# Low parts first, quaternion totals one place later, and rewritten edges in a fused FFN, memory, FFN kernel

## What was changed

In the memory, GpSimd no longer runs two halves and their total in a row: each total comes after the next half of another sum. Retrieve halves, bind halves and totals are interleaved. In both FFN stages GpSimd's first block does the low parts before the inverse deviation of the block (1, 1). At the start the load of x is cut in two halves, the weights are loaded and split matrix by matrix, the split of the biases goes from VectorE to GpSimd, TensorE transposes the first block ahead of folding the biases, and VectorE centres the output weights after the first squares. At the passage from the memory to the second FFN stage, the moments of its first two blocks, its first transposes and its first difference lie inside the last memory steps; the inverse deviation of these two blocks is a square root on ScalarE and a reciprocal on VectorE, no longer a power on GpSimd, and the output of the step before the last goes behind the first key product.

```diff
-        def bind_sum(engine, j, b, i):
-            bind_halves(engine, j, b, i)
-            bind_total(engine, j, b, i)
-
-        def bind_halves(engine, j, b, i):
+        def bind_half(engine, j, b, i, h):
 
             s = 2 * j + b
-            engine.wait_ge(bprod_done[i], s + 1)
-            need(engine, bound_done[i], s)
             p = bprod[:, i, :, :]
-            engine.tensor_tensor(quarters(bhalf[:, i, 0, :]), picked(p, BIND_PLUS), picked(p, BIND_MINUS), ALU.subtract)
-            engine.tensor_tensor(quarters(bhalf[:, i, 1, :]), picked(p, BIND_REST[0]), picked(p, BIND_REST[1]),
-                                 ALU.add).then_inc(bhalf_done[i], 1)
+            if h == 0:
+                engine.wait_ge(bprod_done[i], s + 1)
+                need(engine, bound_done[i], s)
+                engine.tensor_tensor(quarters(bhalf[:, i, 0, :]), picked(p, BIND_PLUS), picked(p, BIND_MINUS), ALU.subtract)
+            else:
+                engine.tensor_tensor(quarters(bhalf[:, i, 1, :]), picked(p, BIND_REST[0]), picked(p, BIND_REST[1]),
+                                     ALU.add).then_inc(bhalf_done[i], 1)
 
         def bind_total(engine, j, b, i):
             s = 2 * j + b
...
 
-            load_x(0, 0)
+            def load_weights(i, w):
+                sp.dma_start(wffn[:, i, :, :], w.rearrange("(f p) n -> p f n", p=P)).then_inc(weights_in[i], 16)
+
+            sp.dma_start(tiles(0, CT // 2), rows(x, 0, 0, CT // 2)).then_inc(first_in, 16)
+            sp.dma_start(tiles(CT // 2, CT // 2), rows(x, 0, 1, CT // 2)).then_inc(x_in[0], 16)
+            load_weights(0, w_k)
+            load_x(1, 0)
             sp.dma_start(cols[:, :], columns).then_inc(cols_in, 16)
+            load_weights(1, w_r)
             sp.dma_start(wo[:, :, :], w_o.rearrange("(f p) n -> p f n", p=P)).then_inc(wo_in, 16)
-            for i, w in enumerate((w_k, w_r, w_v)):
-                sp.dma_start(wffn[:, i, :, :], w.rearrange("(f p) n -> p f n", p=P)).then_inc(consts_in, 16)
-            load_x(1, 0)
+            load_weights(2, w_v)
...
+            def split_weights(i):
+                dve.wait_ge(weights_in[i], 16)
+                own(nc.vector.tensor_copy(wffn_hi[:, i, :, :], wffn[:, i, :, :]))
+                nc.vector.tensor_tensor(wffn_lo[:, i, :, :], wffn[:, i, :, :],
+                                        wffn_hi[:, i, :, :].bitcast(F32), ALU.subtract).then_inc(weights_ready, 1)
+
+            def halve_value_weights():
+                dve.wait_ge(weights_in[2], 16)
+                nc.vector.tensor_scalar(wffn[:, 2, :, :], wffn[:, 2, :, :], 0.5, None, ALU.mult).then_inc(weights_ready, 1)
...
                             if first:
                                 square(j, b, 0)
                                 square(j, b, 1)
+                                first_squared()
                             mix_key(nj, nb, 0)
                             mix_key(nj, nb, 1)
...
+                def scales_by_root(b):
+
+                    dve.wait_ge(e["var_done"], b + 1)
+                    nc.vector.reciprocal(rstd[:, b, :], f_std[:, b, :]).then_inc(e["rstd_done"], 1)
+                    dve.wait_ge(e["rstd_done"], b + 1)
+                    nc.vector.scalar_tensor_tensor(shift[:, b, :], mv[:, b, :, 0], -1.0, rstd[:, b, :],
+                                                   ALU.mult, ALU.mult).then_inc(e["shift_done"], 1)
...
                         if not has(b, 1):
-                            start_last()
+
+                            retrieve(j, b, 0)
+                            store_x(*at(j, b, -3))
+                            next_stats(1)
+                            next_difference()
+                            retrieve(j, b, 1)
+                            ln_stats(*at(j, b, -1))
+                            own_stats(*at(j, b, -1))
+                            ln_moments(*at(j, b, -1))
+                            next_key(lambda: ln_inverse(*at(j, b, -1)))
+                            next_scales(1)
+                            continue
                         if has(b, -1) and not has(b, -2):
                             x_variance(2, NT - CT, NT)
...
             nc.vector.memset(ones[:, :], 1.0)
-            stats_of(0, 0)
+            first_stats()
+            split_weights(0)
+            stats_of(0, 1)
+            split_weights(1)
             scale_output_weights()
-            prepare_memory()
-            split_weights_high()
-            split_weights_low(0, 1)
-            stats_of(0, 1)
-            first_mix(lambda: None, lambda: None, lambda: None)
-            split_weights_low(1, 2)
+            first_mix()
+            halve_value_weights()
+            dve.wait_ge(consts_pool, 1)
+            nc.vector.tensor_scalar(eps_pos[:, :], pos[:, :], LN_EPS, None, ALU.mult)
             stats_of(1, 0)
-            centre_output_weights()
-            ffn_steps(lambda: x_variance(0, 0, CT), lambda: x_scales(0, 0, CT))
+            ffn_steps(lambda: x_variance(0, 0, CT), lambda: x_scales(0, 0, CT), centre_output_weights)
...
+                def root(b):
+                    act.wait_ge(e["stats_done"], b + 1)
+                    nc.scalar.activation(f_std[:, b, :], mv[:, b, :, 1], ACT.Sqrt, bias=eps_tile[:, 0:1]).then_inc(e["var_done"], 1)
+
+                def first_normalize(b):
+
+                    act.wait_ge(bhalf_done[b], MS)
+                    normalize(0, b)
...
                 def body(j, has):
                     for b in range(2):
-                        if has(b, 3):
+                        first = not has(b, -1)
+                        if has(b, 3) and not first:
                             inverse_std(*at(j, b, 3))
                         if has(b, -1):
                             residual(*at(j, b, -1))
...
                         if has(b, 1):
                             key_low(pool, nc.gpsimd, e, *at(j, b, 1))
                             receptance_low(*at(j, b, 1))
+                        if first:
+                            inverse_std(1, 1)
...
-                bind_sum(nc.gpsimd, 0, 0, 0)
-                bind_sum(nc.gpsimd, 0, 0, 1)
+                for i in range(2):
+                    bind_half(nc.gpsimd, 0, 0, i, 0)
+                    bind_half(nc.gpsimd, 0, 0, i, 1)
+                    if i == 0:
+                        bind_total(nc.gpsimd, 0, 0, 0)
 
                 def body(j, has):
+
                     for b in range(2):
-                        if has(b, -1):
-                            ret_sum(nc.gpsimd, *at(j, b, -1), 1)
-                        if has(b, 1):
-                            bind_sum(nc.gpsimd, *at(j, b, 1), 0)
-                        else:
-                            last_begins()
-                        ret_sum(nc.gpsimd, j, b, 0)
-                        if has(b, 1):
-                            bind_sum(nc.gpsimd, *at(j, b, 1), 1)
+                        behind, ahead = has(b, -1), has(b, 1)
+                        if behind:
+                            ret_half(nc.gpsimd, *at(j, b, -1), 1, 0)
+                        bind_total(nc.gpsimd, j, b, 1)
+                        if behind:
+                            ret_half(nc.gpsimd, *at(j, b, -1), 1, 1)
+                        if ahead:
+                            bind_half(nc.gpsimd, *at(j, b, 1), 0, 0)
+                        if behind:
+                            ret_total(nc.gpsimd, *at(j, b, -1), 1)
+                        if ahead:
+                            bind_half(nc.gpsimd, *at(j, b, 1), 0, 1)
+                        ret_half(nc.gpsimd, j, b, 0, 0)
+                        if ahead:
+                            bind_total(nc.gpsimd, *at(j, b, 1), 0)
+                        ret_half(nc.gpsimd, j, b, 0, 1)
+                        if ahead:
+                            bind_half(nc.gpsimd, *at(j, b, 1), 1, 0)
+                        ret_total(nc.gpsimd, j, b, 0)
+                        if ahead:
+                            bind_half(nc.gpsimd, *at(j, b, 1), 1, 1)
...
+                def body(j, has, next_transposes, warm):
                     for b in range(2):
+                        if not has(b, 1):
+
+                            sum_upto(j, b, 0)
+                            output(*at(j, b, -3))
+                            next_transposes()
+                            sum_after(*at(j, b, -1), 1)
+                            ret_transposes(j - 1, b)
+                            sum_after(j, b, 0)
+                            sum_upto(j, b, 1)
+                            warm()
+                            output(j - 1, b)
+                            continue
                         if has(b, 2):
...
-            keep_warm(v_flat[:, 3 * D:4 * D], 4)
+            keep_warm(k_ps[:, 0, 0:D], 7)
+            transposes(0, 0)
             fold_bias()
-            keep_warm(v_flat[:, 3 * D:4 * D], 4)
-            transposes(0, 0)
-            bias_rows()
-            keep_warm(k_ps[:, 0, 0:D], 8)
```

(109 more changed lines are left out.)

146 lines of the change are left out of this document (65 added, 81 removed).

## The computation

```python
def ffn(x, W_r, W_k, W_v, mu_r, mu_k):            # x is 2 x 4096 x 256, float32
    x_prev = concat([zeros, x[:, :-1]], axis=1)
    xr = mu_r * x + (1 - mu_r) * x_prev
    xk = mu_k * x + (1 - mu_k) * x_prev
    return sigmoid(xr @ W_r.T) * (relu(xk @ W_k.T) ** 2 @ W_v.T)

def attn(x, ...):
    keys = (x @ Wk.T + bk) as 64 quaternions      # each divided by its norm
    values = (x @ Wv.T + bv) as 64 quaternions
    memory = cumsum(quat_mul(values, keys), axis=1)
    retrieved = quat_mul(memory, conj(keys)) / sqrt(position)
    return x + layernorm(retrieved) * ln_g + ln_b, through Wo, plus bo

x = x + 0.5 * ffn(layernorm(x))
x = x + attn(layernorm(x))
x = x + 0.5 * ffn(layernorm(x))
```

## The kernel as it stood

| | us |
|---|---|
| median of 3 runs | 660.34 (659.42 to 661.02) |
| the profiled execution's own time | 659.36 |
| its span | 657.6 |
| TensorE busy | 614.8 (93%) |
| VectorE busy | 565.3 (86%) |
| GpSimd busy | 543.8 (83%) |
| ScalarE busy | 467.7 (71%) |
| chain that ended last: share of PE, of POOL | 47%, 33% |

### Profiler output for the unedited kernel

How to read it: one execution, slowest core, us unless ns; L and a number is a source line. 1 busy time by engine, 2 the same in 40 slices (tenths; PEclk the granted TensorE clock), 3 DMA queues, 4 the chain that set the end, 5 groups by cost and what they waited for, 6 DMA issues and landing times.

```text
span 657.6 us, 12259 instructions
## 1 busy us (share of the span) xinstructions
PE 614.8 (93%) x3336; PEld 522.8 (80%) x3337; DVE 565.3 (86%) x1170; ACT 467.7 (71%) x853; POOL 543.8 (83%) x626
## 2 busy tenths in 40 slices
PE   7889999999987899999999999999587999999997
PEld 6679889899876777777778777777476998988996
DVE  5979999998868999999999999999957787887773
ACT  3747767767667888888888888888276677677662
POOL 3298888987847999999999999999945889889863
PEclk9989999999998999999999999999998999999999
DMA  8730000000000000000000000000000110111111
GB/s 255 233 120 2 0 0 0 0 0 1 1 1 1 0 2 0 0 0 0 0 0 0 0 0 0 0 0 1 0 1 1 65 64 32 64 52 44 64 65 65
DMA packets 19257, 18.66 MB, mean 28 GB/s; under 512 B 1312, under 2 KB 19232, under 8 KB 19232
## 3 DMA queue, kind: packets, MB, share of 16 engines
q1 hardware_dynamic: 19232, 18.36, 8.7%
HBM read 9.97 MB, written 8.39 MB: 28 GB/s over the span
## 4 chain that ended last, share of the span: by engine, by line
PE 47%; POOL 33%; issue 12%; DVE 6%; ACT 2%; POOLq 1%; DVEq 0%; ACTq 0%
PE bank L1140 27%; PE bank L1171 15%; POOL bhalf L266 7%; POOL rhalf L286 7%; POOL bhalf L267 7%; POOL rhalf L287 6%; PE bank L1154 4%; POOL kact L274 3%; POOL ret L294 1%; DVE st L399 1%; POOL xk_lo L300 1%; PE bank L1131 1%; ACT xn L753 1%; DVE xk L421 1%; DVE wffn_lo L361 1%
## 5 line engine op out<-in xcount | busy, mean ns | idle before, releaser
L1230 PE MATMUL bank<-wkv,m_xnT 128*128 128x256 f32 x480 | 117.8, 389 | 1.8 <-ACT m_xnT L847 1.8
L1171 PE MATMUL bank<-wffn,kact 128*128 128x256 f32 x512 | 116.1, 380 | 2.1 <-DVE kact L429 2.1
L1230 PEld LDWEIGHTS bank<-wkv,m_xnT 128*128 128x128 f32 x480 | 89.8, 192 | 24.0 <-ACT m_xnT L847 8.3
L1171 PEld LDWEIGHTS bank<-wffn,kact 128*128 128x128 f32 x512 | 94.9, 190 | 14.1 <-issue 2.4
L300 POOL TENSOR_TENSOR xk_lo<-xk,xk_hi 128x1024 fp32r<-128x1024 f32 x30 | 71.1, 2370 | 32.1 <-ACT xk_hi L761 32.1
L1039 POOL TENSOR_TENSOR xr_lo<-xr,xr_hi 128x1024 fp32r<-128x1024 f32 x32 | 75.7, 2367 | 13.1 <-ACT xr_hi L767 11.7
L1046 POOL TENSOR_TENSOR res<-res,gating_buffers 128x1024 f32 (+1 forms) x31 | 74.7, 2410 | 13.8 <-DVE gating_buffers L436 12.5
L602 DVE TENSOR_TENSOR xn<-bank,khat 128x1024 f32<-128x1024 f32 x64 | 77.7, 1216 | 2.2
L602 DVE TENSOR_TENSOR gating_buffers<-bank,khat 128x1024 f32<-128x1024 f32 x64 | 77.4, 1209 | 0.0
L1286 PE MATMUL bank<-wo_centred,normedT 128*128 128x256 f32 x256 | 66.4, 389 | 11.7 <-DVE res L639 11.2
L753 ACT ACTIVATE xn<-res,shift,rstd 128x256 f32 (+1 forms) x128 | 66.5, 593 | 9.8 <-POOL shift L1024 8.6
(11 more groups left out here) (135 smaller groups left out, 1610.4 us busy)
## 6 DMA issues: line engine op xcount, KB each, us to landing
res<-x SPq DMA_DIRECT2D x16, 512.0 KB, 4.4
out<-res SPq DMA_DIRECT2D x15, 512.0 KB, 2.9
out<-res SPq DMA_DIRECT2D x2, 256.0 KB, 2.2
wo<-w_o SPq DMA_DIRECT2D x1, 256.0 KB, 4.4
wffn<-w_k SPq DMA_DIRECT2D x1, 256.0 KB, 4.4
wffn<-w_r SPq DMA_DIRECT2D x1, 256.0 KB, 4.6
wffn<-w_v SPq DMA_DIRECT2D x1, 256.0 KB, 5.0
wkv<-w_kv SPq DMA_DIRECT2D x1, 256.0 KB, 5.7
```

The costliest lines, as they stand in the source:

```text
L1171: last = nc.tensor.matmul(dst[:, i, :], x[:, f, i * P:(i + 1) * P], wffn[:, w, f, :], start=f == 0, stop=f == FC - 1)
L1230: last = nc.tensor.matmul(dst[:, i, :], m_xnT[:, f, i * P:(i + 1) * P], wkv[:, f, col:col + D], start=False, stop=f == FC - 1, skip_group_ ...
```

## Forecast, written ahead of the run

GpSimd was taken to set the memory's pace, with TensorE and VectorE close behind, and the edges to lie on the path by themselves. The terms 9 + 2 + 5 + 3.5 + 3 = 22.5 us gave 638 us, range 630 to 649 us.

## Timing with the edit

Faster: a run takes 1.8% less time than it did.

The changed kernel takes 647.98 us (median of 4 runs, 647.45 to 648.16) where the kernel before takes 659.88 us beside it: a ratio of 0.9817, with a 95% interval of 0.980 to 0.9835. It is 11.9 us faster. The profiled execution took 648.11 us, with a span of 646.4 us.

The account below looks back on a forecast made before the run.

Parts of the forecast that it names:

- the memory: Memory steps: totals one place later hide four waits of 0.13 us; 0.3 us in some 31 steps, 9 us.
- the edges: Start, first FFN stage, passage and second FFN stage: on the path by themselves, as TensorE follows right behind; 13.5 us.
- The way to slower: Memory: retrieve's later total delays VectorE's moments 0.69 us in 32 steps, 22 us; about 669 us; chance of slower 0.05.
- The start: First block: TensorE transposes xn when complete at 10.25 us, not at 12.33 behind warming and bias work; 2 us.
- The second block of the first stage: From 20 to 40 us: TensorE's idle for squares and the second block's low key part shrinks; 5 us.
- The same order in the second stage: Second FFN stage: the first stage's new order again; 3.5 us.
- The passage: Memory to second FFN stage: moments, transposes and difference brought forward into TensorE's idle 4.13 us of 10; 3 us.

## Looking back

### Why the prediction was right in its direction and in the memory, and wrong at the edges

The forecast was 638 us (630 to 649), as a sum of 9 us in the memory and 13.5 us at the edges. Measured were 647.98 us against 659.88 us, 1 us inside the slow end of the range. The direction was no luck, as both parts gained. That the time still lies in the range is in part luck, since the edges gave a third of what the sum took off for them. The main cause of the gain is the order of GpSimd's sums in the memory: with that order alone the kernel took 652.63 us against 659.81 us, 7.2 us of the 11.9 us. With the edges alone it took 655.11 us against 659.53 us, 4.4 us. In what follows, a lead is how much sooner than in the kernel before the same piece of work starts, in one profile of each.

- **The memory: right, slightly too large.** The forecast said that a total waits 0.13 us for its half's write, four times a step, that other engines allow 0.3 us of these 0.52 us, and that 31 steps give 9 us. The step fell from 8.83 to 8.54 us, 0.29 us. Over the stretch from the first bind half to the 58th bind total the lead grew by 7.4 us, where 0.29 us in each of its 28.5 steps would make 8.3 us: the first four steps gained only 0.2 us together (34.4 us where they took 34.6). The Trainium skill, in "GPSIMD Engine Reference", section 2.1 Instruction dispatch, says that what waits on a GpSimd instruction's semaphore is held until the written data has landed in SBUF; the trace agrees, with 0.82 us behind a half that is waited for and 0.69 us behind one that isn't.
- **The way to slower: it did not come.** The forecast's strongest danger was that VectorE would pay a place of 0.69 us in each step, as its moments wait for a total that comes later. In the changed kernel's list of waits, from 240 to 430 us, this wait is no longer there. It was 7.1 us in the kernel before.
- **The start: right in size.** 2 us were forecast for transposing the first block ahead of TensorE's other work; the transposition starts at 9.87 us and not 12.33, and the first key product 2.7 us sooner. No run had the new start alone.
- **The second block of the first stage: failed.** 5 us were forecast, for squares freed from VectorE's weight work and for low parts ahead of the inverse deviation. The lead grew by 1.4 us, from 2.7 to 4.1 us. The squares gave 0.1 us. TensorE's 1.71 us of idle for them in the profile before, which the forecast counted, hung on one VectorE instruction, the low part of the receptance weights, that a GpSimd instruction kept out: it took 2.89 us. With only GpSimd's sums in the memory reordered, so with the same code here, it took 0.69 us and TensorE didn't wait at all. In the changed kernel's profile another VectorE instruction was kept out (2.38 us), and the first value product waited 0.98 us for the centred weights, which VectorE now forms right behind the squares (until 24.59 us, where the product starts at 24.85 us); in four other kernels with this start that instruction took 0.18 us or less, and TensorE didn't wait there. The low parts did remove the 3.9 us of idle in front of the second key product, but the forecast didn't follow what the deviation behind them delays: ScalarE stands 2.82 us in front of GpSimd's shift with a relu in its list behind, so TensorE stands 2.07 us in front of the value product. It then runs 16 matmuls in 5.41 us, not 3.72 us, as the granted clock was 0.50 (1.2 GHz) from 38.0 to 41.4 us; the kernel before had such a stretch too, from 36.0 to 39.4 us, behind its idle of 3.9 us. With that relu moved ahead of the normalization, in both stages, the kernel took 642.22 us, 5.8 us less than the changed kernel, of which 3.5 us is the two waits and up to 1.7 us that clock.
- **The same order in the second stage: mis-sized.** 3.5 us were forecast, and the lead grew by 2.6 us, from 8.6 to 11.2 us, with the same wait behind it (2.0 us). Putting the deviation back ahead of the low parts in both stages cost 7.5 us (655.51 us). That is close to what the forecast held this order to be worth, but partly by luck: only 4.3 us of it lies where the order differs (TensorE's idle differs by 3.7 us), and 3.0 us lies in the memory and the passage, whose code is the same and where this kernel had a granted clock of 0.50 in stretches and the changed one 1.00.
- **The passage: failed, with the wrong sign.** 3 us were forecast, from TensorE's idle of 4.13 us. The first key product of the second stage does start with a lead of 13.6 us, 2.1 us more than at the end of the memory. But the first value product has only 8.6 us, so the passage loses 2.9 us. From the first key product to the first value product it took 9.6 us before and 14.6 us after. About 2 us is the output product that moved behind the key product; 1.8 us is TensorE's wait for the last normalization, held up by a reciprocal that stands in VectorE's list behind a store, which waits 4.16 us for that same output; and in front of the value product TensorE waits 1.4 us for another store, where it waited 0.4 us before for the square. With the reciprocal ahead of the store, the second of these was gone, the stretch took 12.6 us, and the kernel 646.33 us, 1.7 us less than the changed kernel. The forecast counted idle time that work could fill, and not what the moved work would stand in front of.

What stays open: which part of the 4.4 us of the edges belongs to each of them in a timed run, since clock and chance move them by 1 to 2 us; how much of the 11.9 us is clock, as the kernel before ran at a mean granted clock of 0.984 to 0.992 and the changed one at 0.994 or more (in the two profiles the clock fell to 0.50 three times between 20 and 640 us before and twice after, and one such stretch costs at most 1.7 us); and whether the round of unit keys, projection, square and inverse sets the memory's step now. Shortening VectorE's moments in it to half their columns left the step at 8.53 us, so VectorE's own list does not.

### What to carry to other kernels

Where an engine sums in the pattern half, half, total, put an independent instruction between the last half and its total: it cost nothing here and gave 0.29 us a step in all but the first and last few of 32 steps, though the four waits came to 0.52 us. When work is put off to free an engine, follow whoever waits for that work down his own list: what stands behind the wait there (here a relu) is delayed too, and a forecast by idle time alone counts a gain that only moves. Before an idle time of a single profile goes into a sum, see whether another profile of the same code has it: 1.71 us of the idle counted here was gone in the next one. Count a passage from the first product before it to the first product after it, since a lead in its middle can be given back.

### What the runs showed of the hardware that was not expected

A VectorE instruction of 0.18 us took 2.38 us in the changed kernel, when it started 0.22 us after a large GpSimd one. The timeline of the changed kernel:

```profile
17.20 2.57 POOL L1084 TENSOR_TENSOR xr_lo<-xr,xr_hi 128x1024 fp32r<-128x1024 f32 x1 [1.42 <-ACT xr_hi L792]
...
17.42 2.38 DVE L721 TENSOR_SCALAR eps_pos<-pos 128x32 f32<-128x32 int32 x1
```

With the edges alone, the same two came in the other order, by 0.10 us:

```profile
17.82 0.18 DVE L721 TENSOR_SCALAR eps_pos<-pos 128x32 f32<-128x32 int32 x1
...
17.92 2.40 POOL L1084 TENSOR_TENSOR xr_lo<-xr,xr_hi 128x1024 fp32r<-128x1024 f32 x1
```

The same happened at the first value product of the first stage. The kernel before, and then that with the new order of the totals alone, whose code is the same up to there:

```profile
19.65 2.49 POOL L1039 TENSOR_TENSOR xr_lo<-xr,xr_hi 128x1024 fp32r<-128x1024 f32 x1 [4.07 <-ACT xr_hi L767]
19.80 2.89 DVE L361 TENSOR_TENSOR wffn_lo<-wffn,wffn_hi 128x512 fp32r<-128x512 f32 x1
27.63 3.69 PE L1171 MATMUL bank<-wffn,kact 128*128 128x256 f32 x16 [1.71 <-DVE kact L429]
...
20.09 0.69 DVE L357 TENSOR_TENSOR wffn_lo<-wffn,wffn_hi 128x512 fp32r<-128x512 f32 x1
20.21 2.83 POOL L1035 TENSOR_TENSOR xr_lo<-xr,xr_hi 128x1024 fp32r<-128x1024 f32 x1 [4.62 <-ACT xr_hi L763]
26.12 3.62 PE L1186 MATMUL bank<-wffn,kact 128*128 128x256 f32 x16
```

In these pairs whoever started first kept the other out, and what decided 2.2 us of VectorE was about a tenth of a microsecond. The first value product shows it: it started 1.5 us apart in these two profiles of the same start, and at 24.85 and 25.18 us in the two profiles of the new start in which VectorE was kept out, but at 24.01 to 24.54 us in the four in which it wasn't. The Trainium skill, in "SBUF — State Buffer", section Who interferes with whom, says that issue order and not the shape of the operation decides who blocks; the traces agree.

TensorE's granted clock fell to 0.50 (1.2 GHz) in stretches near the edges of the stages, each time behind an idle time of TensorE of 1.6 to 4.0 us, but such an idle time did not always bring a fall. Of four kernels that waited 1.86 to 2.07 us in front of the second value product of the first stage, three had the fall and took 5.41 us for the product's 16 matmuls, and one, that with the edges alone, stayed at 1.00 and took 3.72 us. In the kernel before, a matmul of 512 columns took 0.63 us between 36.0 and 39.4 us, at 0.50, and 0.40 us at the full clock (2.4 GHz). The order of work near a stage's edge thus has a price that its idle time alone doesn't show, and which differs between profiles of the same code.
